# A Swin block's attention and MLP: another prologue, fc2 in parts, and the second norm's moments moved

## The diff under test

The relative bias is no longer made from one-hot matrices and DRAM: 7 transfers put, for every key, the run of table rows that begins at its own offset on one partition, one VectorE copy orders them by head, and one-pass products with a small reversing matrix put them into PSUM in both orders. The loads are split in two lists: what the first unit needs first goes on ScalarE's queue, the rest goes on SyncE's queue between image rows. Some memsets go to GpSimd and some go later. In the loop, fc2's 16 and 12 products are cut into 8+8 and 2+10 around `scores_for_max`; `layernorm_stats` is cut in two and its second part, for the second norm, goes from the end of group 1 to behind `maxima` of group 2; GpSimd's normalise of it is cut in two signals, the last two slots going behind the next group's `divide_heads`.

```diff
@@ sync
-            for o in range(2):
-                sp.dma_start(hot(o, 0)[0:128, :], k_hot[o, 0:128, :]).then_inc(hot_in, 16)
-                sp.dma_start(hot(o, 1)[0:NREL - 128, :], k_hot[o, 128:NREL, :]).then_inc(hot_in, 16)
-            for j in range(BUFS - 1):
-                load(sp, rows_of(0, j), j)
...
+            load(sp, rows_of(0, 0), 0)
+            for i in range(WS):
+                first = REACH * i * NH
+                sp.dma_start(runs[WS * i:WS * i + WS, :], bass.AP(
+                    rel_bias_table.tensor, rel_bias_table.offset + first, [[NH, WS], [1, RUN * NH]])).then_inc(runs_in, 16)
+            sp.dma_start(rev[:], k_rev).then_inc(runs_in, 16)
+            load(sp, rows_of(0, 1), 1)
+            for dst, src in weight_loads:
+                sp.dma_start(dst, src).then_inc(weights_in, 16)
+            load(sp, rows_of(0, 2), 2)
@@ gpsimd
+            pool.memset(qs[1][:], 0.0)
+            pool.memset(ks[1][:], 0.0).then_inc(zeroed_next, 1)
...
             normalise(0, X[0], xn1, 1, range(WS))
+            pool.memset(vb[1][:], 0.0).then_inc(blocks_zeroed[1], 1)
+            set_blocks(pool, 1, blocks_set_next)
...
                     add_proj_bias(nxt, n1)
+                    divide_heads(group + 2)
                     inverse_deviation(1, n2)
-                    divide_heads(group + 2)
-                    normalise(1, X2[past], xn2, n2, range(WS))
+                    normalise(1, X2[past], xn2, n2, range(HALVES[0]))
+                    normalise(1, X2[past], xn2, n2, range(HALVES[0], HALVES[0] + 1))
                     divide_heads(group + 3)
+                    normalise(1, X2[past], xn2, n2, range(HALVES[0] + 1, WS))
                     add_fc2_bias(past, n2)
@@ scalar
-            for dst, src in weight_loads:
-                act.dma_start(dst, src).then_inc(weights_in, 16)
-            act.wait_ge(weights_in, 16 * N_WEIGHTS)
+            for dst, src in first_loads:
+                act.dma_start(dst, src).then_inc(first_in, 16)
+            act.wait_ge(first_in, 16 * N_FIRST)
@@ vector
             dve.wait_ge(x_in[0], MOVED)
-            layernorm_stats(0, X[0], 1)
+            layernorm_stats(0, X[0])
+            layernorm_moments(0, 1)
...
+            dve.wait_ge(runs_in, 16 * (WS + 1))
+            dve.tensor_copy(by_head[:, :, 0:N].rearrange("p h (a b) -> p h a b", a=WS),
+                            bass.AP(runs, 0, [[RUN * NH, N], [1, NH], [REACH * NH, WS], [NH, WS]])).then_inc(by_head_set, 1)
+            dve.memset(vb[0][:], 0.0).then_inc(blocks_zeroed[0], 1)
+            set_blocks(dve, 0, blocks_set)
+            dve.wait_ge(first_in, 16 * N_FIRST)
+            dve.wait_ge(bias_full, 1)
...
+            layernorm_stats(0, X[1])
+            layernorm_moments(0, 2)
+            dve.memset(probs[1][:], 1.0)
+            dve.memset(oT[0][:], 0.0)
+            dve.memset(oT[1][:], 0.0)
+            dve.memset(h2T[:], 0.0)
+            dve.memset(X[3][:], 0.0)
+            dve.memset(X2[2][:], 0.0)
+            dve.wait_ge(weights_in, 16 * N_WEIGHTS)
...
                         maxima((g + 2) % GROUPS, group + 2)
+                        if g == 2:
+                            layernorm_moments(1, u4 + (j + 1))
                         turn_back((g - 1) % GROUPS, group, oT[(j if g else j - 1) % 2])
...
                         if g == 1:
-                            layernorm_stats(1, X2[past], u4 + (j + 1))
+                            layernorm_stats(1, X2[past])
@@ tensor
+            pe.wait_ge(by_head_set, 1)
+            for e in range(2):
+                mm(AT[HALF * e:HALF * e + HALF, 0, 0:ROWS * PAIR].rearrange("k (h q) -> k h q", q=N), rev[:],
+                   by_head[:, e:NH:2, 0:N], start=True, stop=True)
...
+            pe.wait_ge(first_in, 16 * N_FIRST)
...
-            def turn_rows(s, key):
+            def turn_rows(s, key, normed_halves):
 
                 for half, x in enumerate("ab"):
+                    pe.wait_ge(normed[1], normed_halves + half)
                     bank, full = wait_bank(pe, s, (*key, "T" + x))
...
                         if g == 2:
-                            fc2(s, (j,), 0)
+                            fc2(s, (j,), 0, 0, 8)
                             wait_all_read(pe, s, [(j, x) for x in ("Qa", "Qb", "Ka", "Kb")])
                         if g == 3:
                             pe.wait_ge(normed[0], s * UNITS + (j + 3))
                             turn_windows(s, (j, "T1"))
+                            fc2(s, (j,), 1, 0, 2)
                         wait_apart(pe, st_drained, 2 * group + 2)
                         scores_for_max(g2, j2 % 2, kind2)
...
                         if g == 2:
+                            fc2(s, (j,), 0, 8, 16)
                             values(s, j)
                         if g == 3:
-                            fc2(s, (j,), 1)
-                            pe.wait_ge(normed[1], s * UNITS + (j + 1))
-                            turn_rows(s, (j,))
+                            fc2(s, (j,), 1, 2, 12)
+                            turn_rows(s, (j,), s * (2 * UNITS) + 2 * j + 1)
```

More of the change, by code:

```diff
@@ L39 @@
 HIDDEN = 4 * C
-NREL = (2 * WS - 1) ** 2
+REACH = 2 * WS - 1
+RUN = (REACH + 1) * (WS - 1) + 1
 EPS = 1e-5
@@ L77, in shape_constants @@
     a = np.arange(N)
[L78 to L85, removed]
+    rev = np.zeros((N, HALF), np.float32)
+    rev[N - 1 - a, a] = 1
+    k["k_rev"] = rev
     col, row = (a % WS < WS - SHIFT), (a // WS < WS - SHIFT)
@@ L138, in swin_program @@
 def swin_program(nc, x, norm1_g, norm1_b, qkv_w, qkv_b, rel_bias_table, proj_w, proj_b, norm2_g, norm2_b,
-                 fc1_w, fc1_b, fc2_w, fc2_b, k_perm, k_ident, k_hot, k_mask, k_rows16, k_turn16, k_spread, k_select,
+                 fc1_w, fc1_b, fc2_w, fc2_b, k_perm, k_ident, k_rev, k_mask, k_rows16, k_turn16, k_spread, k_select,
                  k_parts, out):
@@ L172, in swin_program @@
         minus_half = sb("minus_half", [TOK, WS])
-        table = sb("table", [128, 2, NH])
+        rev = sb("rev", [N, HALF])
+        runs = sb("runs", [N, RUN * NH])
+        by_head = sb("by_head", [N, NH, HALF])
         mask = sb("mask", [128, 3, N])
@@ L189, in swin_program @@
         ks = [sb(f"ks{i}", [128, NWIN, 2 * HALF]) for i in range(2)]
-        first_hot = sb("first_hot", [128, 2, N * N])
         vb = [sb(f"vb{i}", [128, NWIN, NH // 2 * 2 * PHD]) for i in range(2)]
@@ L202, in swin_program @@
         gT = [sb(f"gT{i}", [128, 4, HALVES[i] * TOK]) for i in range(2)]
-        scratch = nc.dram_tensor("bias_scratch", [2, NH, N, N], F32).ap()
         AT = ps("AT", [128, ROWS, 512])
@@ L211, in swin_program @@
         weights_in = sem("weights_in")
-        table_in, hot_in = sem("table_in"), sem("hot_in")
-        zeroed = sem("zeroed")
+        first_in, runs_in = sem("first_in"), sem("runs_in")
+        zeroed, zeroed_next = sem("zeroed"), sem("zeroed_next")
+        heads_padded, by_head_set = sem("heads_padded"), sem("by_head_set")
         consts_set, part_bias_set = sem("consts_set"), sem("part_bias_set")
-        bias_full, bias_copied, blocks_set = sem("bias_full"), sem("bias_copied"), sem("blocks_set")
-        blocks_zeroed = sem("blocks_zeroed")
-        scratch_out, bias_in, bias_ready = sem("scratch_out"), sem("bias_in"), sem("bias_ready")
+        bias_full, blocks_set, blocks_set_next = sem("bias_full"), sem("blocks_set"), sem("blocks_set_next")
+        blocks_zeroed, bias_ready = [sem(f"blocks_zeroed{i}") for i in range(2)], sem("bias_ready")
         bv_wide_set, bv_projected, bproj_ready = sem("bv_wide_set"), sem("bv_projected"), sem("bproj_ready")
@@ L294, in wait_all_read @@
             e.sem_inc(passed[e.engine], 1)
-        weight_loads = [
[L297 to L302, removed]
+        first_loads = [
+            (wqkv[:], qkv_w), (perm[0][:], k_perm[0]), (perm[1][:], k_perm[1]), (g1[:], norm1_g.unsqueeze(1)),
+            (b1[:], norm1_b.unsqueeze(1)), (parts[:], k_parts),
+            *((bqkv[:, t:t + 1], qkv_b[C * t:C * t + C].unsqueeze(1)) for t in range(2)),
+            (mask[:].rearrange("p a b -> p (a b)"), k_mask), (rows16[:], k_rows16), (turn16[:], k_turn16),
+            (spread[:], k_spread), (select[:], k_select),
+        ]
+        weight_loads = [
+            (wproj[:], proj_w), (bv[:], qkv_b[2 * C:3 * C].unsqueeze(1)),
+            (bproj[:], proj_b.unsqueeze(0).to_broadcast([TOK, C])), (ident[:], k_ident),
+            (g2[:], norm2_g.unsqueeze(1)), (b2[:], norm2_b.unsqueeze(1)), (w1[:], fc1_w),
             *((bias1[:, c:c + 1], fc1_b[C * c:C * c + C].unsqueeze(1)) for c in range(4)),
-            (bproj[:], proj_b.unsqueeze(0).to_broadcast([TOK, C])),
+            (w2[:], fc2_w.rearrange("(c p) k -> p c k", c=4)),
             (bfc2[:], fc2_b.unsqueeze(0).to_broadcast([TOK, C])),
-            (bv[:], qkv_b[2 * C:3 * C].unsqueeze(1)), (wproj[:], proj_w), (mask[:].rearrange("p a b -> p (a b)"), k_mask),
-            (table[:, 0, :], rel_bias_table[0:128, :]),
```

(144 more changed lines are left out.)

## The program it belongs to

```python
shortcut = x
h = _layernorm(x, norm1_g, norm1_b)
h = jnp.roll(h, shift=(-SS, -SS), axis=(1, 2))                      # SS = 3
hw = h.reshape(B, H // WS, WS, W // WS, WS, C).transpose(0, 1, 3, 2, 4, 5).reshape(-1, N, C)   # N = 49
qkv = (hw @ qkv_w + qkv_b).reshape(-1, N, 3, NH, HD).transpose(2, 0, 3, 1, 4)
q, k, v = (qkv[0], qkv[1], qkv[2])
attn = jnp.einsum('bhnd,bhmd->bhnm', q * SCALE, k)
bias = rel_bias_table[REL_IDX].transpose(2, 0, 1)                   # table (169, 16) -> (16, 49, 49)
attn = attn + bias[None]
attn = attn.reshape(B, NW, NH, N, N) + MASK[None, :, None]
attn = jax.nn.softmax(attn.reshape(-1, NH, N, N), axis=-1)
ow = jnp.einsum('bhnm,bhmd->bhnd', attn, v).transpose(0, 2, 1, 3).reshape(-1, N, C)
ow = ow @ proj_w + proj_b
x = shortcut + roll_back(ow)
m = _layernorm(x, norm2_g, norm2_b)
m = jax.nn.gelu(m @ fc1_w + fc1_b, approximate=False)
out = x + (m @ fc2_w + fc2_b)
```

## Where the time went without the edit

| | |
|---|---|
| median of 3 runs | 4409.82 us (4409.44 to 4412.24) |
| the profiled execution's own time | 4407.51 us |
| its span | 4405.6 us |
| granted TensorE clock, mean | 0.999 |
| TensorE matmul busy | 4148.5 us (94%) |
| TensorE weight load busy | 3129.1 us (71%) |
| VectorE busy | 3755.1 us (85%) |
| ScalarE busy | 3023.9 us (69%) |
| GpSimd busy | 2704.0 us (61%) |
| first slice of 40: TensorE, VectorE, GpSimd | 30%, 30%, 0% |
| GpSimd power (L432), 259 times | 1501 ns each |
| GpSimd divided heads (L424), 1026 times | 380 ns each, two a group |
| fc2's matmuls (L916), 7280 | 859.7 us busy in total |

### One profiled run, no edit

The page is one execution under the profiler, slowest core; times in us unless marked ns, Lnnn a source line. Parts: engine busy times, 40 slices in busy tenths (PEclk is TensorE's granted clock), DMA queues, the critical chain, the costliest instruction groups (busy, mean ns, idle before and its releaser), DMA issues.

```text
span 4405.6 us, 200936 instructions
## 1 busy us (share of the span) xinstructions
PE 4148.5 (94%) x88985; PEld 3129.1 (71%) x88985; DVE 3755.1 (85%) x8676; ACT 3023.9 (69%) x4390; POOL 2704.0 (61%) x3362
## 2 busy tenths in 40 slices
PE   3999999999999999999999999999999999999999
PEld 0677777777777777777777777777777777777777
DVE  3788888888888888888888888888888888888886
ACT  0667767777777767767767766776776776766765
POOL 0665665665665666666666666666666666666665
PEclk9999999999999999999999999999999999999999
DMA  2001101101101101101101101011011011011011
GB/s 57 14 25 29 29 25 29 29 25 29 28 25 29 29 25 29 29 25 28 29 25 29 28 26 29 25 29 29 25 28 29 25 29 27 26 29 27 26 29 28
DMA packets 50679, 121.97 MB, mean 28 GB/s; under 512 B 19194, under 2 KB 20314, under 8 KB 49450
## 3 DMA queue, kind: packets, MB, share of 16 engines
q1 hardware_dynamic: 45586, 107.88, 9.1%
q10 hardware_dynamic: 4234, 1.22, 0.1%
HBM read 57.36 MB, written 51.69 MB: 25 GB/s over the span
## 4 chain that ended last, share of the span: by engine, by line
PE 78%; ACT 9%; DVE 7%; issue 5%; ACTq 1%; POOL 0%; DMA 0%; DVEq 0%; POOLq 0%
PE GB L916 19%; PE GB L908 11%; PE AT L874 9%; PE GB L819 9%; DVE probs L659 6%; PE GB L829 6%; PE GB L899 5%; PE PV L888 5%; PE AT L851 4%; ACT probs L537 4%; PE AT L870 4%; PE AT L862 3%; ACT L544 3%; PE GB L812 2%; ACT gT L544 2%
## 5 line engine op out<-in xcount | busy, mean ns | idle before, releaser
L439 POOL TENSOR_SCALAR xn<-X,moments,rstd 112x128 f32<-112x128 f32 x1813 | 1413.5, 794 | 27.7 <-POOL rstd L432 27.7
L537 ACT ACTIVATE probs<-probs 113x784 f32<-113x784 f32 x1024 | 877.8, 857 | 508.2 <-DVE probs L659 496.1
L659 DVE TENSOR_TENSOR probs<-AT,bias 113x784 f32<-113x784 f32 x1024 | 948.5, 967 | 319.2 <-PE AT L874 319.2
L668 DVE TENSOR_REDUCE mneg<-AT 113x16 bf16<-113x784 f32 x1028 | 945.3, 961 | 119.0 <-PE AT L862 90.7
L424 POOL TENSOR_TENSOR divided<-by_query,inv 128x112 f32<-128x112 f32 x1026 | 367.8, 380 | 956.4 <-DVE inv L695 944.8
L916 PE MATMUL GB<-w,gT 128*112 128x128 f32 x7280 | 859.7, 276 | 1.1 <-issue 0.6
L908 PE MATMUL GB<-h2T,w 128*128 128x448 f32 (+1 forms) x2080 | 785.5, 511 | 55.1 <-ACT gT L544 52.3
L916 PEld LDWEIGHTS GB<-w,gT 128*112 128x112 f32 x7280 | 808.7, 177 | 17.8 <-issue 1.6
L432 POOL TENSOR_TENSOR rstd<-vareps,minus_half 112x7 f32<-112x7 f32 x259 | 388.8, 1501 | 690.1 <-DVE vareps L652 676.3
L908 PEld LDWEIGHTS GB<-h2T,w 128*128 128x128 f32 x2080 | 363.4, 189 | 332.7 <-ACT gT L544 168.6
L544 ACT ACTIVATE gT<-GB,bias 128x448 f32<-128x448 f32 (+1 forms) x1040 | 574.7, 587 | 23.0 <-PE GB L908 3.3
(11 more groups left out here) (62 smaller groups left out, 5168.0 us busy)
## 6 DMA issues: line engine op xcount, KB each, us to landing
X<-in_x SPq DMA_DIRECT2D x262, 112.0 KB
out_dram<-X SPq DMA_DIRECT2D x256, 112.0 KB
X<-in_x SPq DMA_DIRECT2D x262, 84.0 KB
out_dram<-X SPq DMA_DIRECT2D x256, 84.0 KB
first_hot<-k_hot SPq DMA_DIRECT2D x2, 1200.5 KB
vb<-k_hot SPq DMA_DIRECT2D x2, 384.5 KB
w<-in_L_conv_fc_w ACTq DMA_DIRECT2D x2, 256.0 KB
bias_scratch<-vb SPq DMA_DIRECT2D x2, 150.1 KB, 2.8
```

Of the source, the lines that this page charges most:

```text
L439: last = pool.tensor_scalar(dst[:, t, :], src[:, t, :], moments[i][:, t, 0:1], rstd[i][:, t:t + 1], ALU.subtract, ALU.mult)
L537: nc.scalar.activation(tile, tile, ACT.Exp).then_inc(probs_ready, 1)
L659: dve.tensor_tensor(probs[g % 2][0:ROWS_USED, strips, cols].rearrange("p r (w c) -> p r w c", c=PAIR), AT[0:ROWS_USED, strips, cols].rearr ...
L668: dve.tensor_reduce(mneg[g % 2][:, 2 * p:2 * p + 2, 0:2 * GW], AT[0:ROWS_USED, 2 * p:2 * p + 2, 0:SLOT].rearrange("p r (a k) -> p r a k", ...
```

## Timing with the edit

The kernel now needs 3.2% less time.

| | before | after |
|---|---|---|
| median | 4409.63 us (4 runs, 4407.0 to 4412.24) | 4269.22 us (4 runs, 4267.11 to 4270.89) |
| ratio, 95% interval | | 0.9681 (0.9665 to 0.9698) |
| span of the profiled execution | 4405.6 us | 4266.5 us |
| TensorE, VectorE, ScalarE, GpSimd busy | 94, 85, 69, 61% | 97, 85, 71, 64% |
| loop's first scores (`scores`, unit 0) | 129.57 us | 35.97 us |

The kernel became 140 us faster. A unit's length is worked out from the copy that moves the heads' edge, which runs once a unit: its first and last starts are 138.7 and 4374.8 us before, 45.1 and 4236.6 us after, 128 units apart. The span's 139.1 us are 93.6 us of prologue, 44.6 us of loop (0.35 us in each of 128 units) and 0.9 us at the end.

The account below looks back on a forecast made before the run. The prediction took TensorE, 94% busy, to bound the steady loop. From 4410 us it subtracted 50 us for the loop and 87 us for the prologue, giving 4273 us, with a range of 4235 to 4312 us.

Parts of the forecast that it names:

- the term: Prologue: first transposes at about 20 to 25 us, loop's start at about 42 instead of 129.6, removing about 87 us.
- both waits close: Loop, TensorE's waits on VectorE ahead of maxima scores (47.1 us) and shifted scores (39.7 us) should close, 0.68 us a unit.
- 0.3 us of it comes back as a wait for GpSimd: Loop, second half of the normalise: GpSimd ends at 2018.1 to 2018.5, TensorE wants it at 2018.1; some 0.3 us a unit.
- the matmuls themselves are the same: Loop, TensorE: with fc2 cut up the matmuls stay the same, so no cost was counted for the cut.
- the loop's term: Loop: net gain of 0.4 us a unit, 128 times, 50 us.
- both come when VectorE is behind: Loop: reason given for the two waits; the second norm's moments stand before the third group's biased scores.
- the way to the other side: Loop: GpSimd's late second half holds TensorE 1.5 us a unit; unit grows 0.8 us, kernel about 4425 us; slower 0.03.

## Looking back

### Why the prediction was right in its total, and where it was not

The main cause is the prologue. The loop's first scores start at 36.0 us instead of 129.6, which is 93.6 of the span's 139.1 us, and with the new prologue on the old loop the kernel took 4313.6 us against 4410.4 us. I had put it at 87 us, from a first transpose at 20 to 25 us and a loop at 42: the transposes began at 16.9 us and the loop at 36.0. The mechanism held; the term was 7 us too small, because the first image rows and loads were there sooner than I had assumed. The statistics of the first norm start at 6.85 us, and the norm then took 9.9 us, near the 9 us forecast.

What took the 94 us in the kernel before: its first product waited 51.6 us for loads, its one-hot products took 34.9 us with TensorE busy 34.3 of them, and the trip through DRAM and the masks took 17.4 us. The first norm's statistics came only behind these 103.9 us. In the changed kernel the bias stands in PSUM at 14.5 us, while GpSimd still normalises the first rows, so all of this is off the path. The order of the loads counts for little: with all 26 loads back in one queue, in the old order and all of them waited for, the kernel took 4274.5 us (5 us more), and they had landed at 17.8 us. That run has neither the two loads of the table nor the 3.1 MB of one-hot matrices that stood in the other queue. That these matrices are what delayed the small loads is the likely reading; no run put them back alone. How they would have done so stays open: over the 51.6 us the transfer engines were at 37% and 110 GB/s, at 79% in the first 10 us but at 8% between 30 and 40 us, when ScalarE was still held for 15.6 us in issuing two loads of 0.5 KB (from 21.6 us; 1.9 us for the same two in the run without the matrices).

The loop gave 44.6 us where I had forecast 50 (I had taken a unit as 33.15 us; over all 128 it was 33.09). The step "both waits close" held: the waits for VectorE ahead of the scores for the maxima and ahead of the shifted scores, 47.1 and 39.7 us before, are at nothing and 1.6 us, which is 0.67 us a unit. The step "0.3 us of it comes back as a wait for GpSimd" held in kind and was a little large: TensorE's weight load waits 27.6 us in total for the last two normalised slots, about 0.2 us a unit, and with the divided heads of the group put behind all seven slots, the wait closed and a unit took 0.21 us less (4239.8 us in all).

Two steps failed. The first is "the matmuls themselves are the same", by which the cut of fc2 was free. With the GpSimd wait closed too, a unit takes 32.53 us, so 0.56 of the 0.67 us were got, and 0.1 us a unit, some 15 us in all, are missing. The rows show where the cut costs: before, fc2's 32 instructions in group 2 went from 2004.94 to the next load of weights at 2008.62, 3.68 us or 0.115 us each, and after, 16 of them go from 2022.52 to 2024.45, 1.93 us where 1.84 would be their share, and again 1.93 us in the second piece, 0.18 us more a unit. In group 3 the two pieces also take 0.18 us more than the whole (0.62 and 2.16 against 2.60 us), but the transposes ahead of them, which now lead into fc2 and not into the scores for the maxima, take 0.22 us less without their wait, so the cut there costs nothing to speak of. With fc2 cut on the old loop, the unit grew by 0.16 us more than the waits for VectorE did. So the cut costs between 0.1 and 0.2 us a unit; it was not isolated closer. This miss and the too large GpSimd wait nearly cancelled, and that the loop's term came so near is in part luck.

The second is the reason given for the two waits, "both come when VectorE is behind", with the second norm's moments in its way. In the kernel before VectorE itself stood idle for TensorE's scores ahead of both, 0.47 us before the biased scores (then TensorE waited 0.38 us) and 0.55 us before the maxima (then 0.28 us), and so in nearly all units. TensorE had too little to do meanwhile, and the cut of fc2 by itself gave it that: with the moments left where they were, both old waits closed. But with half of fc2 gone from in front of the scores for the maxima in group 2 (the third group), a new wait of 0.80 us for the biased scores opened there, and this is the wait that the moved moments close.

So the prediction, which summed the two loop edits together, did not see how they hang together. Alone on the new prologue, the moved moments made the kernel 194 us slower (4507.8 us) and fc2 in parts 37.5 us slower (4351.2 us); together they made it 44 us faster. The moments behind the maxima are only early enough for GpSimd if the maxima themselves come early, and that is what half of fc2 behind the scores for the maxima does. With that half whole again and all else kept, the kernel took 4503.4 us. That the kernel would get slower through GpSimd's late second half was the way to the other side that the prediction named (1.5 us a unit, 4425 us in all); it is what happened with fc2's first half whole (1.4 us a unit) and with fc2 whole in both groups (1.0 us a unit). Both ended above 4425 us, as the waits for VectorE, which that sum took as closed, were still there in part.

### What to carry to other kernels

When several small edits move work between engines in a ring of waits, sum them together and not one by one: here each of two edits loses alone, and only the pair gains. When an engine waits for another, look whether that one was idle just before: if it was, it is not late, and what lacks is other work for the first to do meanwhile. After a wait is closed, look for the last producer on the slower engine and ask what stands ahead of it in its own program: putting the work with slack (here the divided heads) behind it gave 29 us more. And what is cut from a prologue that runs once comes off the total in full: here a constant built from a few KB of table was ready with its masks at 19.9 us, and the same one made from loaded matrices and a trip through DRAM at 103.9 us.

### What the runs showed of the hardware that was not expected

VectorE's add of an epsilon to 112x7 numbers takes 171 ns as a rule, but in the kernel before one of the two a unit took up to 1397 ns. In one unit it began while GpSimd ran a 2.11 us add, and ended when that did:

```profile
2004.25 2.11 POOL L446 TENSOR_TENSOR X<-X,bproj 112x896 f32<-112x896 f32 x1
...
2005.13 1.25 DVE L652 TENSOR_SCALAR vareps<-moments 112x7 f32<-112x7 f32 x1
```

In the changed kernel, where GpSimd is idle at that point, all 259 of them take 170 to 172 ns, and the group's busy time is 44.3 us against 112.4 us. On the new prologue with fc2 cut and the moments left ahead of the biased scores, one takes 0.63 us, from 2028.07 to 2028.70, and GpSimd's add ends at 2028.67. So a part of what stood ahead of the biased scores was no work, but a block: there, by an estimate from 0.63 less 0.17 us, 0.46 of the 0.80 us that TensorE waits. The Trainium skill, on the page "SBUF — State Buffer", section "Who interferes with whom", states that the two engines share a pair of ports, that `tensor_scalar` can take it in its 2-port modes, and that the second to come "fully blocks"; the trace agrees, with an end at 2006.38 against GpSimd's 2006.36. Which mode the instruction ran in is not shown here.
